# Moving GpSimd's scalings and the reads of two routing tables in a fused conv and mixture-of-experts kernel

### What does this kernel compute?

```python
x = x + conv_gate(_ln_c(x))                    # covariance square root by Newton steps, two small matrix products, a sigmoid gate
t = _to_tokens(x)                              # (32, 256, 64)
u = _ln_t(t)
logits = einsum('bsd,de->bse', u, gate_w) + gate_b        # 16 experts
top_probs, top_idx = top_k(softmax(logits), 2)
dispatch = sum(one_hot(top_idx, 16) * (top_probs / sum(top_probs))[..., None], axis=-2)
h1 = einsum('bsd,edh->bseh', u, w1)            # hidden 128
h2 = einsum('bsd,edh->bseh', u, w2)
expert_out = einsum('bseh,eho->bseo', silu(h1) * h2, w3)
x = t + einsum('bseo,bse->bso', expert_out, dispatch)     # every expert runs on every token
```

### What was edited?

SyncE reads all of table 1 first, its part for k = 2 to 7 cut in two, and the plain part of table 0 last. GpSimd scales up to step 11 before its first `weigh`; the rest of its scalings stand between the weighings, and its addition to `acc` comes at the end. TensorE turns the first table behind `expand(0)`, ScalarE keeps it ahead of `silu(1)`, step 3 moves ahead of the second pair's routing on TensorE, ScalarE and VectorE, and the first pair's transposition back and its final additions come behind the last steps.

```diff
--- before.py
+++ after.py
@@ -30,7 +30,7 @@
 
 ROW_PARTS = (slice(0, 2), slice(2, 4))
 TOKEN_PARTS = ((slice(0, 3), slice(3, 4)), (slice(0, J),))
-DISPATCH_PARTS = ((slice(4, 5), slice(5, 6), slice(6, EP), slice(0, PLAIN)), (slice(0, 1), slice(1, 2), slice(2, EP)))
+DISPATCH_PARTS = ((slice(4, 5), slice(5, 6), slice(6, EP), slice(0, PLAIN)), (slice(0, 1), slice(1, 2), slice(2, 4), slice(4, EP)))
 
 
 PLACES = {
@@ -279,9 +279,8 @@
             write_table(0)
             read_table(0, (0, 1, 2))
             write_table(1)
-            read_table(1, (0, 1))
+            read_table(1, (0, 1, 2, 3))
             read_table(0, (3,))
-            read_table(1, (2,))
             sp.wait_ge(o_made, 1)
             sp.dma_start(out_v[:, 0, :], o_buf[:, 0, :]).then_inc(o_out[0], 16)
             sp.wait_ge(o_left, 1)
@@ -363,27 +362,23 @@
             token_inverse(1, 0)
             scale(4)
             weights(1)
-            scale(5)
-            scale(6)
-            scale(7)
+            for n in range(5, 12):
+                scale(n)
             weigh(0)
+            scale(12)
             weigh(1)
             add(1)
-            scale(8)
-            scale(9)
+            scale(13)
             weigh(2)
-            scale(10)
             add(2)
+            scale(14)
             weigh(3)
-            scale(11)
             add(3)
-            scale(12)
+            scale(15)
 
             pool.wait_ge(acc_kept, 1)
             pool.wait_ge(summed, PLAIN - 1)
             nc.gpsimd.tensor_tensor(acc[:, 0, :], acc[:, 0, :], y_buf[:, 0, :], ALU.add).then_inc(summed, 1)
-            for n in range(13, STEPS):
-                scale(n)
 
         @block.scalar
         def _(act):
@@ -457,14 +452,14 @@
                 stage_of(stage, c)
             share(0)
             silu(0)
+            keep_dispatch(0)
             silu(1)
-            keep_dispatch(0)
             keep_plain(0)
             silu(2)
             keep_tokens()
+            silu(3)
             keep_plain(1)
             share(1)
-            silu(3)
             keep_plain(2)
             silu(4)
             keep_dispatch(1)
@@ -679,16 +674,15 @@
             token_normalise(1, 0)
             hidden(2, 0)
             hidden(2, 1)
+            hidden(3, 0)
+            hidden(3, 1)
             search(1)
             find(1)
-            hidden(3, 0)
-            hidden(3, 1)
             for n in range(4, STEPS):
                 for e in range(2):
                     hidden(n, e)
-                if n == 13:
-                    finish_first(0)
-                    finish_first(1)
+            finish_first(0)
+            finish_first(1)
             dve.wait_ge(last_right, 1)
             nc.vector.tensor_copy(o_buf[:, 1, J * C // 2:], ps_last[1][:, 0:J * C // 2]).then_inc(o_right, 1)
 
@@ -897,34 +891,29 @@
             logits(0)
             pe.wait_ge(tanh_made, PAIRS)
             expand(0)
+            transpose_dispatch(0)
             expand(1)
-            transpose_dispatch(0)
             pe.wait_ge(w3_in, 16)
             project_plain(0)
             expand(2)
             pe.wait_ge(dT_kept, 1)
             turn_tokens(1, slice(0, J))
+            expand(3)
             project_plain(1)
             logits(1)
-            expand(3)
             project_plain(2)
-            expand(4)
-            pe.wait_ge(y_kept, 3)
-            transpose_dispatch(1)
-            expand(5)
-            project_plain(3)
-            project(4)
-            expand(6)
-            expand(7)
-            project(5)
-            project(6)
-            for n in range(EP, STEPS, 2):
+            for n in range(4, STEPS, 2):
                 expand(n)
+                if n == 4:
+                    pe.wait_ge(y_kept, 3)
+                    transpose_dispatch(1)
                 expand(n + 1)
-                project(n - 1)
+                if n == 4:
+                    project_plain(3)
+                else:
+                    project(n - 1)
                 project(n)
-                if n == 12:
-                    untranspose()
+            untranspose()
             for i in range(2):
                 residual_last(i)
             project_last(0)
```

### What did one profiled run look like?

How to read it: one execution, slowest core, us unless ns; L and a number is a source line. 1 busy time by engine, 2 the same in 40 slices (tenths; PEclk the granted TensorE clock), 3 DMA queues, 4 the chain that set the end, 5 groups by cost and what they waited for, 6 DMA issues and landing times.

```text
span 96.0 us, 1329 instructions; the slowest of 8 cores (93.7 to 96.0 us)
## 1 busy us (share of the span) xinstructions
PE 75.1 (78%) x400; PEld 37.7 (39%) x400; DVE 45.6 (48%) x175; ACT 32.2 (34%) x81; POOL 34.0 (35%) x59
## 2 busy tenths in 40 slices
PE   0069999757799999999999900008999999999990
PEld 0036678656553333634234100005433335253590
DVE  4796545268473975597508200000352654738301
ACT  6034424312104367166547020000242625426310
POOL 5352002205003210349600000999999992000000
PEclk9999999999999999999999975555589999999999
DMA  1200699500000002580056989993000000001001
GB/s 55 69 14 14 184 195 187 99 7 0 0 0 0 0 14 82 155 210 0 14 147 124 114 195 221 214 222 79 0 3 0 0 0 7 0 0 55 0 0 55
DMA packets 8263, 6.56 MB, mean 68 GB/s; under 512 B 3392, under 2 KB 6208, under 8 KB 8256
## 3 DMA queue, kind: packets, MB, share of 16 engines
q1 hardware_dynamic: 8256, 6.47, 32.6%
HBM read 6.14 MB, written 0.33 MB: 67 GB/s over the span
## 4 chain that ended last, share of the span: by engine, by line
PE 61%; DMA 18%; DVE 9%; SPq 4%; issue 2%; ACT 1%; POOL 1%; DVEq 0%
PE bank L827 15%; DMA disp<-dispatch 14%; PE bank L835 9%; PE bank L861 8%; PE bank L699 6%; PE bank L832 6%; SPq L277 4%; PE bank L848 3%; DMA xs<-in_x 2%; DMA dispatch<-dT 2%; PE bank L880 2%; PE bank L726 2%; PE bank L714 2%; DVE stats L498 1%; DVE tn L525 1%
## 5 line engine op out<-in xcount | busy, mean ns | idle before, releaser
L657 DVE TENSOR_TENSOR g_buf<-s_buf,bank 128x512 f32<-128x512 f32 x32 | 21.9, 687 | 30.4 <-ACT s_buf L452 16.0
L827 PE MATMUL bank<-xst,w_in 64*128 64x512 f32 x64 | 33.9, 685 | 0.0
L452 ACT ACTIVATE s_buf<-bank 128x512 f32<-128x512 f32 x32 | 18.9, 596 | 33.9 <-PE bank L827 33.9
L835 PE MATMUL bank<-xd,w_in 64*128 64x512 f32 x48 | 22.3, 680 | 10.0 <-POOL xd L347 10.0
L827 PEld LDWEIGHTS bank<-xst,w_in 64*128 64x128 f32 x64 | 12.6, 216 | 12.8 <-issue 9.9
L347 POOL TENSOR_TENSOR xd<-xst,disp 128x512 f32<-128x512 f32 x12 | 15.1, 1275 | 5.9 <-DMA disp<-dispatch 5.9
L835 PEld LDWEIGHTS bank<-xd,w_in 64*128 64x128 f32 x48 | 8.1, 207 | 14.1 <-issue 13.6
L861 PE MATMUL bank<-g_buf,w 128*64 128x512 f32 x44 | 10.7, 604 | 0.0
L832 PE MATMUL bank<-xst,w_in 64*128 64x512 f32 x16 | 10.2, 808 | 0.0
L352 POOL TENSOR_TENSOR y_buf<-y_buf,disp 128x512 f32<-128x512 f32 x4 | 5.0, 1264 | 12.8 <-issue 12.8
L714 PE MATMUL bank<-ident,xn 128*128 128x128 f32 x4 | 1.8, 463 | 5.7 <-DVE xn L558 5.7
(11 more groups left out here) (122 smaller groups left out, 88.5 us busy)
## 6 DMA issues: line engine op xcount, KB each, us to landing
disp<-dispatch SPq DMA_DIRECT2D x2, 768.0 KB, 14.3
w_in<-in_L_ffn_w SPq DMA_DIRECT2D x4, 256.0 KB, 8.4
disp<-dispatch SPq DMA_DIRECT2D x8, 128.0 KB, 3.6
disp<-dispatch SPq DMA_DIRECT2D x2, 512.0 KB, 9.0
w<-in_L_ffn_w SPq DMA_DIRECT2D x1, 512.0 KB, 6.3
disp<-dispatch SPq DMA_DIRECT2D x2, 256.0 KB, 4.8
xs<-in_x SPq DMA_DIRECT2D x2, 128.0 KB, 2.7
out<-o_buf SPq DMA_DIRECT2D x1, 128.0 KB, 1.7
```

Of the source, the lines that this page charges most:

```text
L452: nc.scalar.activation(s_buf[:, done % S_BUFS, :], ps_h1[done % TRIPLE][:, :], ACT.Silu).then_inc(silu_done, 1)
L657: nc.vector.tensor_tensor(g_buf[:, n % G_BUFS, e, :], s_buf[:, done % S_BUFS, :], ps_h2[done % TRIPLE][:, :], ALU.mult).then_inc(hidden_ma ...
L827: nc.tensor.matmul(ps_h1[done % TRIPLE][:, :], w_in[halves[1 - e], k, e, :], xst[halves[1 - e], q, :], start=True, stop=True).then_inc(h1_ ...
L835: nc.tensor.matmul(ps_h2[done % TRIPLE][:, :], w_in[own, k, e, :], xd[own, (scaled(n) - 1) % XD_BUFS, :], start=True, stop=True).then_inc( ...
```

### What were the times without the change?

| | |
|---|---|
| median of 3 runs (lowest to highest) | 98.77 us (98.26 to 105.73) |
| the profiled execution, its own time | 97.76 us |
| its span, slowest core | 96.0 us |
| busy: TensorE, VectorE, GpSimd, ScalarE | 75.1, 45.6, 34.0, 32.2 us |
| DVE multiply `hidden` (L657), mean | 687 ns |
| GpSimd 128x512 multiply `scale` (L347) / `weigh` (L352), mean | 1275 / 1264 ns |
| the two 768 KB reads of table 1 (k = 2 to 7), issue to landing, median | 14.3 us |
| the last TensorE work: from the end of the last `expand` to the end of the span | 88.40 to 96.0 us |

### Did it help?

The kernel now needs 4.8% less time.

The changed kernel took 93.7 us (median, 93.13 to 94.57) beside 98.52 us before; the ratio is 0.952, with a 95% interval of 0.944 to 0.961. Run again beside the experiments it took 93.58 us against 98.41, again 0.952 (0.943 to 0.961). A ratio with an interval compares only executions in the faster of a program's two states; a ratio without one is the quotient of the medians.

What follows compares the result with a forecast made beforehand. TensorE paces to step 11 (near 65 us), then GpSimd after the last read; step 15 ends near 80.5, plus 0.6 and 7.6 gives span 88.7, a gain near 7; 6.5 off 98.5 predicts 92.0 us, range 89.5 to 95.0.

Steps and rivals of the forecast that it cites:

- The hole ahead of step 8 closes: TensorE ahead of step 8: xd(8) ready near 53.5 us, TensorE goes on at 54, removing 9.97 us of idleness.
- The low clock: TensorE after its old idle time: clock halved from about 57 to 67 us, costing roughly 2.5 us on steps 8 and 9.
- the feared course: Stall before step 12 halves the clock, GpSimd's gaps keep it there, tail doubles: about 100 us; slower by over 2%, chance 0.03.
- A new wait ahead of step 12, then GpSimd's pace: scale(12) stands behind weigh(0): TensorE waits some 3 us before step 12, then GpSimd paces it to xd(15) at 79 us.
- The landing of the last read: The plain part of table 0, now read last: reads end near 51.2 + 14.3 = 65.5 us, as before.
- the reads were to start where they did: Turning of table 1 stays where it was, so its reads still start near 47 us.
- GpSimd's eleven operations: GpSimd from 65.5 us, about 1.23 us each, delivering xd(12) at 68 and xd(15) at 79.
- the last step behind its scaling: End of the expert part: xd(15) comes at 79 us and step 15 ends near 80.5 instead of 88.4.
- the tail: After step 15: the old 7.6 us plus 0.6 us for the transposition back, which moved behind it.
- a margin: Allowance for a lower clock after the new waits: 6.5 us taken off 98.5 instead of the gain near 7.

### Why was the prediction right, and the term that was mis-sized?

**The main cause.** GpSimd's scalings for steps 8 to 11 no longer stand behind weighings that wait for the plain part of table 0, and the weights of those steps are read ahead of that part. This closes a 10 us hole in TensorE ahead of step 8 and opens a smaller one of 3.2 us ahead of step 12, with further short waits behind it. It takes both halves. With the new reads alone, everything else as before, the kernel took 104.23 us against 98.35 (1.061): TensorE waited 16.2 us ahead of step 8. With the old reads put back and all the rest of the change in place it took 97.01 us against 98.41 (0.990, interval 0.979 to 1.001): the hole, 8.2 us, had moved to step 10. With both it took 93.58 us (0.952). With both, and the front (the earlier first table, step 3 forward) put back, it took 93.5 us (0.950), so the front is not the cause. Two smaller things were not run by themselves: cutting the read of k = 2 to 7 in two, apart from the new order, and the later place of the transposition back and the final additions.

**The hole ahead of step 8 closes: right.** The forecast had TensorE going on at 54 us without a wait. Its h2 product started at 55.59 us with none, 9.5 us sooner than before and 1.6 later than forecast. The Trainium skill, "DMA: Bandwidth & Descriptors", section "Queues, rings and completion order", says that each DMA engine takes a ring's descriptors in the order of the ring. The same section of the Trainium skill adds that a later descriptor may still finish its write before an earlier one. By the order of the ring a part issued ahead of another also tends to land ahead; the traces agree: on every core, before and after, the parts landed in the order of their issue, and on the slowest core the plain part was in use at 59.92 us when it was issued third, and at 68.31 when issued last.

**The low clock: right in kind, a little short in size.** The forecast read the low stretch before as about 57 to 67 us and its cost on steps 8 and 9 as roughly 2.5 us. The strip shows it from the slice at 55.2 to the one that ends at 72.0 us. The chain of the kernel before:

```profile
65.10 2.16 PE bank L835 x4
67.27 1.71 PE bank L827 x4
68.97 1.56 PE bank L835 x4
70.53 0.77 PE bank L827 x2
71.31 1.87 PE bank L861 x8
```

After its idle time TensorE ran the 14 products that were left of steps 8 and 9 in 6.21 us, at a mean granted clock of 0.59, between 2.4 and 1.2 GHz. Undisturbed, all 16 of them took 3.64 (55.58 to 59.22), so 14 would take 3.2: the cost was 3.0 us. The clock fell again after the new hole. Windows of the changed kernel's slowest core (stretch, length, busy time of PE, PEld, DVE, ACT, POOL with counts, granted clock, DMA share, GB/s):

```profile
54.00:66.60 12.60, 12.60 (x57) 4.49 (x53) 6.47 (x10) 5.79 (x10) 3.22 (x3) 1.00 0.90 201
66.60:71.00 4.40, 1.18 (x5) 0.38 (x3) 0.00 (x0) 0.60 (x1) 2.69 (x3) 0.94 0.03 7
71.00:76.60 5.60, 5.31 (x15) 2.23 (x15) 2.07 (x3) 1.08 (x2) 5.44 (x5) 0.74 0.01 3
76.60:82.30 5.70, 4.71 (x19) 1.63 (x18) 2.06 (x3) 2.39 (x4) 5.62 (x6) 1.00 0.00 0
```

It was at 1.00 from 76.6 to 82.3 us, although GpSimd still set the pace, so the feared course, a low clock up to the end and about 100 us, did not come.

**A new wait ahead of step 12, then GpSimd's pace: right, the length of the wait in part by luck.** Forecast at some 3 us, measured at 3.22. The forecast had TensorE reach step 12 at 65 us and its scaled tokens ready at 68. TensorE reached it at 66.59, 1.6 us late, spent 1.1 us on two products that need no scaled tokens, which the forecast left out, and could start on scaled tokens only at 70.93, 2.9 us late; the errors cancel. From the first weighing to the end of the last scaling, eleven operations took 82.18 - 68.31 = 13.9 us, forecast 13.5.

**The landing of the last read: mis-sized.** The forecast said that the reads would again end near 65.5 us, taking the last issue of the kernel before, 51.2, plus 14.3. But 14.3 us was the median of two reads, and GpSimd waits for both; the slower took 15.8 us, so they ended 1.5 us later, at 67.0. From the kernel before, all transfers into `disp`:

```profile
DMA to landing us min/median/max: 2.8/4.7/15.8
```

And the reads were to start where they did: they started at 47.95 instead of 46.82. Of this 1.1 us, 0.6 is scatter between the slowest cores of the two traces (the first table's weights were summed at 30.25 us in one, at 29.66 in the other; over all eight cores the means are the same), and 0.5 lies between that point and the writing of table 1. This second share comes with the new front: over the cores the stretch takes 14.5 to 14.8 us on average in the three kernels with the old front and 15.2 to 15.6 in the four traces with the new one. Whether the earlier first table or the earlier step 3 causes it was not run. The first weighing was therefore at 68.31, 2.8 us late. That is the slowest core; on the seven others it started between 65.11 and 68.07.

**The sum.** The forecast span was 88.7 us, the measured one 92.2. The 3.5 us are 2.8 from that landing, 0.4 from GpSimd's eleven operations, 0.5 from the last step behind its scaling (84.21 - 82.18 = 2.0, forecast 1.5), less 0.2 in the tail (8.0, forecast 8.2). In time, 92.0 us was forecast and 93.7 measured, a gain of 4.8 instead of 6.5, inside the range of 89.5 to 95.0. The time was closer than the span because of a margin: in both profiled executions the time is 1.8 us above the span, which makes 90.5 us of the forecast span, and the forecast said 92.0, half of the difference for a lower clock. On the slowest core the low clock took none of that, as TensorE still waited for GpSimd after it, 0.29 us ahead of step 13 and 1.03 ahead of step 15. So that margin happened to cover part of the late landing. What the whole wait for the last read costs was measured: with the weighings reading weights that had long landed, in place of the plain part, the kernel took 86.89 us against 98.41, 6.7 less than the changed kernel beside it, and the low clock was gone.

### What carries over to other kernels?

When several parts come through one queue and one engine works in program order, their order and the engine's must be changed together: here the new reads alone made the kernel 6% slower, and the change without them gave 1% that is not clear of the scatter. The parts took about as long in total; what the order chooses is how much of the pacing engine's work stands behind the part that lands last, so put last what the fewest steps need. No run puts all scalings ahead of the weighings; what that would bring is open. When a wait covers two transfers, take the slower one's time, not their median.

### What did the runs show of the hardware that was not expected?

The 3,072 KB of these reads took about 20 us (18.9 to 21.0) in either order, roughly 150 to 166 GB/s from the first issue to the last use: 46.82 us to at most 67.0 before, 47.95 to 68.31 after, 47.37 to 68.38 with the old order put back, and 47.03 to 65.97 with the new reads alone. Cutting one part in two, which adds two issues of about 0.6 us, cost nothing that can be seen beside the spread of 1 to 2 us from core to core.

A stall can cost TensorE more than its length, and by no fixed amount. After 3.22 us of idleness one core had a granted clock of 0.74 over the next 5.6 us; after waits of 4.0 us in all, another had 0.50 for 5 us and 0.57 for 5 more; after one of 1.65 us, a third had 0.50 over 3.4 us. Yet a fourth, in the same execution as the first, waited 2.10, 1.72 and 1.01 us at the same places and had 1.00 throughout, and where the only wait was 1.0 us the clock never fell.
